# A top-6 mixture of 64 experts after an attention block: experts in an order found on the chip, row counts by rank, weights held for twelve

### What does this kernel compute?

```python
scores  = softmax(h @ gate_w.T)                 # 2048 x 64
w, idx  = top_k(scores, 6);  w /= w.sum(-1)
C       = 2 * ceil(2048 * 6 / 64)               # 384 places for each expert
buf[e, pos] = h[token]                          # the tokens that chose e, in order of arrival
g = buf @ w_gate[e].T;  u = buf @ w_up[e].T     # 256 -> 176
y[token] += w * (silu(g) * u) @ w_down[e].T     # 176 -> 256
out = x + y + shared_swiglu(h)                  # shared hidden width 352
```

### What does the change do?

The experts' counts, until now reduced to their maximum, are ranked on the chip. Experts 0 to 11 keep their places and 256 rows; the other 52 follow in falling order of count, with 2 x 128, 120, 112, 104, 96, 88 and 80 rows for 4, 4, 8, 12, 12, 8 and 4 of them. The numbers of the experts lie in SBUF (`ids`), where SyncE reads each one into a register before it issues a load. Weights are held for twelve experts instead of four; the eight new slots lie in tiles that are free by then (`XB`, `zero`, `SMX`, `VW`), and eight more experts' weights are loaded before the experts start. If a count is above its level's rows, all run with 256 rows and a second pass (`crowded`). The loop of the 64 experts is written out.

```diff
+AHEAD = 12
+LEVELS = ((4, 128), (4, 120), (8, 112), (12, 104), (12, 96), (8, 88), (4, 80))
+HALF = [P] * AHEAD + [h for n, h in LEVELS for _ in range(n)]
+KEY = 1 << 18
...
+        lent = [(XB_flat, k) for k in range(3)] + [(zero[:, :], 0)] + [(SMX[:, :], k) for k in range(3)] + [(VW_flat, 0)]
...
+            def expert_rows(e, j, first, nt, half=P):
+                h = (half + 15) // 16 * 16
+                sp.dma_start(XG[0:h, j, 0:nt, :],
+                             slots[bass.ds(e, 1), first:first + nt * h, :].rearrange("e (p t) r -> p (e t) r", t=nt))\
                   .then_inc(xg_loaded[j], 16)
+            def expert(p):
+                return sp.value_load(ids[0:1, bass.ds(p, 1)], min_val=0, max_val=EX - 1)
...
                 if s == LF + 2:
                     for j in range(UN):
                         weights(j, j)
+                if s == 2 * LF:
+                    for j in range(UN, UN + 3):
+                        weights(j, j)
+                    for t in range(TPE):
+                        sp.wait_ge(tile_zeroed[t], 16 * ZN)
+                    sp.wait_ge(a_ready, 16)
+                    sp.wait_ge(b_ready, 16)
+                    weights(UN + 3, UN + 3)
             steps(step)
+            sp.wait_ge(pt_done, RG * NT)
+            for j in range(UN + 4, UN + 7):
+                weights(j, j)
+            sp.wait_ge(pv_done, RG * NT)
+            weights(AHEAD - 1, AHEAD - 1)
             sp.wait_ge(routed, 1)
...
-            with sp.Fori(0, EX // UN - 1) as i:
-                for j in range(UN):
-                    hold(sp, et_done, i * UN + (j + 1))
-                    hold(sp, idx_ready, i * UN + (j + 1))
-                    expert_rows(i * UN + (j + UN), j, 0, n0)
-                    hold(sp, dn_done, i * UN + (j + 1))
-                    weights(i * UN + (j + UN), j)
...
+                for p in range(EX - UN):
+                    sp.wait_ge(et_done, p + 1)
+                    sp.wait_ge(idx_ready, p + 1)
+                    n = p + UN
+                    expert_rows(n if n < AHEAD else expert(n), n % UN, 0, 2, HALF[n])
+                    if p + AHEAD < EX:
+                        sp.wait_ge(dn_done, p + 1)
+                        weights(expert(p + AHEAD), p % AHEAD)
...
             for p in range(3, NPAIR):
-                if p == NPAIR - 1:
+                if p == 3:
                     pe.wait_ge(macc_ready, NT)
                     pe.wait_ge(gexp_ready, NT)
                     pe.wait_ge(topi_ready, NT)
                     pe.matmul(cnt_ps, ones[:, :], Macc[:, :], start=True, stop=True).then_inc(cnt_done, 1)
+                if p == 4:
+                    pe.wait_ge(rank_ready, 1)
+                    pe.wait_ge(x2t_evac, NT)
+                    pe.matmul(order_ps, expert_col[:, :], at_rank[:, :], start=True, stop=True)
+                    pe.matmul(sorted_ps, count_e[:, :], at_rank[:, :], start=True, stop=True).then_inc(order_done, 1)
...
-                            mm = pe.matmul(PS[:, 2 + q, u * MAIN:u * MAIN + n], W1[:, j, d, u * P:(u + 1) * P],
+                            mm = pe.matmul(PS[:, 2 + q, u * MAIN:u * MAIN + n], W1S[j][:, d, u * P:(u + 1) * P],
                                            XET[:, q, d, 0:n], start=(d == 0), stop=(d == DC - 1))
...
-                        pe.matmul(PS[:, 5 + t, c], HE[:, q, 0, t * P:(t + 1) * P], W2[:, j, 0, :], start=True, stop=False)
+                        pe.matmul(PS[0:h, 5 + t, c], HE[:, q, 0, t * h:(t + 1) * h], W2S[j][:, 0, :], start=True, stop=False)
...
+            def ranks():
+                eye = ident[0:EX, 0:EX]
+                dve.wait_ge(cnt_done, 1)
+                dve.wait_ge(order_const, 1)
+                link(dve.tensor_tensor(diag[:, :], cnt_ps[0:EX, :], eye, ALU.mult))
+                link(dve.tensor_reduce(count_e[:, :], diag[:, :], AX.X, ALU.add))
+                link(dve.scalar_tensor_tensor(out=key_row[:, :], in0=cnt_ps[0:EX, :], scalar=float(EX), in1=tie[:, :],
+                                              op0=ALU.mult, op1=ALU.add))
+                link(dve.tensor_tensor(diag[:, :], key_row[:, :], eye, ALU.mult))
+                link(dve.tensor_reduce(key_col[:, :], diag[:, :], AX.X, ALU.add))
+                link(dve.tensor_scalar(above[:, :], key_row[:, :], key_col[:, 0:1], None, ALU.is_gt))
+                link(dve.tensor_reduce(rank[:, :], above[:, :], AX.X, ALU.add))
+                dve.tensor_scalar(at_rank[:, :], iota_e[0:EX, :], rank[:, 0:1], None, ALU.is_equal).then_inc(rank_ready, 1)
+            def order():
+                dve.wait_ge(order_done, 1)
+                link(dve.tensor_tensor(excess[:, :], sorted_ps, room[:, :], ALU.subtract))
+                link(dve.tensor_reduce(most[:, :], excess[:, :], AX.X, ALU.max))
+                link(dve.tensor_scalar(spill[:, :], most[:, :], 0.0, None, ALU.max))
+                link(dve.tensor_copy(crowded[:, :], spill[:, :]))
+                link(dve.tensor_copy(ids[:, :], order_ps[0:1, :]))
+                dve.tensor_copy(by_rank[:, :], order_ps).then_inc(order_ready, 1)
```

More of the change, by code:

```diff
@@ L224, in build, with w1_home, w2_home @@
         XB = sb("XB", [P, NT, D])
+        XB_flat = XB[:, :, :].rearrange("p t d -> p (t d)")
+        VW_flat = VW[:, :, :, :, :].rearrange("p u n h v -> p (u n h v)")
+        lent = [(XB_flat, k) for k in range(3)] + [(zero[:, :], 0)] + [(SMX[:, :], k) for k in range(3)] + [(VW_flat, 0)]
+        def w1_home(j):
+            if j < UN:
+                return W1[:, j]
+            flat, k = lent[j - UN]
+            return flat[:, k * WSLOT:k * WSLOT + 2 * W1C].rearrange("p (c n) -> p c n", c=DC)
+        def w2_home(j):
+            if j < UN:
+                return W2[:, j]
+            flat, k = lent[j - UN]
+            return flat[:, k * WSLOT + 2 * W1C:(k + 1) * WSLOT].rearrange("p (t d) -> p t d", t=2)
+        W1S = [w1_home(j) for j in range(AHEAD)]
+        W2S = [w2_home(j) for j in range(AHEAD)]
         gkv_loaded, wq_loaded = sem("gkv_loaded"), sem("wq_loaded")
@@ L335, in vw_all, with in_flight, rest_in_flight, has @@
             return 48 * (b // UN + 1) - (16 if b % UN == 0 else 0)
-        def in_flight(engine, step):
-            for j in range(UN):
[L340 to L348, removed]
+        def in_flight(engine, step, even):
+            if not even:
+                for p in range(EX):
+                    step(Step(p))
+                return
+            for p in range(AHEAD):
+                step(Step(p))
+            with engine.Fori(0, EX // AHEAD - 2) as i:
+                for j in range(AHEAD):
+                    step(Step(AHEAD + j, i, AHEAD))
+            for p in range(AHEAD * (EX // AHEAD - 1), EX):
+                step(Step(p))
+        def rest_in_flight(engine, step):
+            with engine.Fori(0, EX // AHEAD) as i:
+                for j in range(AHEAD):
+                    step(Step(EX + j, i, AHEAD))
+            for p in range(EX + EX // AHEAD * AHEAD, 2 * EX):
+                step(Step(p))
+        def has(e, end):
+            return e.i is not None or 0 <= e.off < end
+        def even_half(e):
+            return P
+        def graded_half(e):
+            return HALF[e.off]
+        def home(e):
+            return e.off % AHEAD
+        def adds_before(e, nt):
+            return e.turn(32) if nt == 2 else e.turn(16, 16 * EX // UN)
+        def sums_before(e, nt):
+            return e.times(2) if nt == 2 else e.times(1, EX)
         def quarter(v, q):
@@ L439, in _ @@
[L439 to L446, removed]
-            with sp.Else():
-                sp.wait_ge(ew_loaded[0], 64)
+                expert_rows(j, j, 0, 2)
@@ new lines, in _, with rest @@
+            sp.wait_ge(order_ready, 1)
+            full = sp.value_load(crowded[0:1, 0:1], min_val=0, max_val=T)
+            with sp.If(full > 0):
+                with sp.Fori(0, EX // AHEAD - 1) as i:
+                    for j in range(AHEAD):
+                        hold(sp, et_done, i * AHEAD + (j + 1))
+                        hold(sp, idx_ready, i * AHEAD + (j + 1))
+                        expert_rows(expert(i * AHEAD + (j + UN)), j % UN, 0, 2)
+                        hold(sp, dn_done, i * AHEAD + (j + 1))
+                        weights(expert(i * AHEAD + (j + AHEAD)), j)
+                for p in range(EX - EX % AHEAD - AHEAD, EX - UN):
+                    sp.wait_ge(et_done, p + 1)
+                    sp.wait_ge(idx_ready, p + 1)
+                    expert_rows(expert(p + UN), p % UN, 0, 2)
+                    if p + AHEAD < EX:
+                        sp.wait_ge(dn_done, p + 1)
+                        weights(expert(p + AHEAD), p % AHEAD)
+                def rest(p, j):
+                    hold(sp, idx_ready, p + (EX - UN + 1))
+                    hold(sp, dn_done, p + (EX - UN + 1))
+                    e = expert(p)
+                    expert_rows(e, j % UN, MAIN, 1)
+                    weights(e, j % AHEAD)
```

(121 more changed lines are left out.)

190 lines of the change are left out of this document (100 added, 90 removed).

### Where does the old version spend its time?

How to read it: one execution, slowest core, us unless ns; L and a number is a source line. 1 busy time by engine, 2 the same in 40 slices (tenths; PEclk the granted TensorE clock), 3 DMA queues, 4 the chain that set the end, 5 groups by cost and what they waited for, 6 DMA issues and landing times. The chain is left out here.

```text
span 579.0 us, 14638 instructions
## 1 busy us (share of the span) xinstructions
PE 550.9 (95%) x4263; PEld 452.6 (78%) x4263; DVE 366.1 (63%) x1099; ACT 280.6 (48%) x835; POOL 350.0 (60%) x344
## 2 busy tenths in 40 slices
PE   8799999999999889999999999999999999999791
PEld 7688999989988778877777777777777777777581
DVE  4958889999999866555555555555555555555235
ACT  3897789999998511133333333333333333333210
POOL 4482454666566687036666666666666666666743
PEclk9898999999999899999999999999999999999986
DMA  9999999942222222259999999999999999999485
GB/s 295 399 374 395 403 391 388 317 132 101 94 102 102 81 97 106 88 137 237 236 232 227 228 228 226 221 229 229 233 228 233 228 226 232 219 237 217 47 272 180
DMA packets 75472, 128.09 MB, mean 221 GB/s; under 512 B 15201, under 2 KB 50849, under 8 KB 72353
## 3 DMA queue, kind: packets, MB, share of 16 engines
q0 software_dynamic: 27072, 54.84, 38.0%
q1 hardware_dynamic: 46208, 67.66, 37.9%
q10 hardware_dynamic: 2144, 5.00, 2.3%
HBM read 65.13 MB, written 63.18 MB: 222 GB/s over the span
## 5 line engine op out<-in xcount | busy, mean ns | idle before, releaser
L1671 POOL DMA_INDIRECT acc_a<-YE,dest x64 | 99.6, 1556 | 73.9 <-ACT YE L1114 59.8
L1671 POOL DMA_INDIRECT acc_b<-YE,dest x64 | 99.5, 1554 | 47.8 <-ACT YE L1114 36.0
L846 PE MATMUL PS<-XET,W 128*128 128x256 f32 x512 | 127.4, 392 | 0.0
L1657 POOL DMA_INDIRECT expert_rows<-XR,slot x96 | 95.2, 992 | 52.1 <-issue 27.0
L846 PEld LDWEIGHTS PS<-XET,W 128*128 128x128 f32 x512 | 92.2, 189 | 30.6 <-issue 15.9
L1114 ACT ACTIVATE YE<-PS,wsel 128x256 f32<-128x256 f32 x128 | 53.7, 471 | 101.4 <-PE PS L865 101.4
L1484 DVE TENSOR_TENSOR HE<-SL,PS 128x256 f32<-128x256 f32 x64 | 27.0, 421 | 107.9 <-ACT SL L1102 107.9
L940 ACT ACTIVATE SMX<-SMX,smax 128x112 f32<-128x112 f32 x256 | 75.0, 388 | 3.5 <-DVE smax L1326 3.5
L862 PE MATMUL PS<-W,HE 128*128 128x256 f32 x256 | 65.9, 380 | 1.0 <-ACT YE L1114 1.0
L850 PE MATMUL PS<-XET,W 128*112 128x256 f32 x256 | 65.7, 379 | 0.0
L1102 ACT ACTIVATE SL<-PS 128x256 f32<-128x256 f32 x64 | 24.6, 384 | 79.5 <-PE PS L846 79.5
(11 more groups left out here) (179 smaller groups left out, 894.5 us busy)
## 6 DMA issues: line engine op xcount, KB each, us to landing
expert_rows<-zero POOLq DMA_DIRECT2D x24, 1088.0 KB, 14.1
W<-in_w SPq DMA_DIRECT2D x64, 368.0 KB, 3.4
XG<-expert_rows SPq DMA_DIRECT2D x64, 272.0 KB, 4.2
W<-in_w SPq DMA_DIRECT2D x64, 128.0 KB, 3.3
W<-in_w SPq DMA_DIRECT2D x128, 48.0 KB, 3.3
acc_a<-zero ACTq DMA_DIRECT2D x1, 2048.0 KB, 19.5
acc_b<-zero ACTq DMA_DIRECT2D x1, 2048.0 KB
SMX<-acc_a POOLq DMA_DIRECT2D x4, 512.0 KB, 6.3
```

Source lines behind the costliest of these rows:

```text
L846: mm = pe.matmul(PS[:, 2 + q, u * MAIN:u * MAIN + n], W1[:, j, d, u * P:(u + 1) * P], XET[:, q, d, 0:n], start=(d == 0), stop=(d == DC - 1))
L1657: pool.indirect_dma_start(rows, bass.IndirectOffsetOnAxis(ap=slot[:, d2 % UN, k:k + 1], axis=0), XR[:, d2 % UN, :], None, bounds_check=EX ...
L1671: pool.indirect_dma_start(target, bass.IndirectOffsetOnAxis(ap=dest[:, e.slot, t:t + 1], axis=0), YE[:, e.slot, t, :], None, bounds_check= ...
```

### How fast was the old version?

| | |
|---|---|
| time, median of 3 | 585.93 us (584.12 to 587.23) |
| profiled execution: time, span | 580.76 us, 579.0 us |
| busy in the span: PE, weight loads | 550.9 us (95%), 452.6 us (78%) |
| busy: DVE, ACT, POOL | 366.1 us, 280.6 us, 350.0 us |
| DMA moved | 128.09 MB, mean 221 GB/s |
| mean granted clock of TensorE | 0.981 |

### What did the forecast say?

TensorE, busy without a gap, was taken to pace the 64 experts, its time going by moving columns. 585.9 - 29 (shorter rows) + 4 (DMA) + 2 (ranking) = 563 us, range 552 to 577.

### Did it help?

The edit saved 4.5% of the run time.

| | before | after |
|---|---|---|
| time, median | 586.58 us (584.12 to 588.26, 4 runs) | 557.22 us (556.16 to 559.28, 4 runs) |
| ratio, 95% interval | | 0.9552, 0.9508 to 0.9595 |
| profiled execution: time, span | 580.76, 579.0 us | 556.34, 554.6 us |
| DMA moved | 128.09 MB | 125.95 MB |

A second series gave 557.97 us against 583.53 (0.9574, 0.9530 to 0.9618). The two medians of the table alone would make 0.950; the ratio on record, 0.9552, is nearer to what the second series and the later medians of the kernel before, 584.4 and 583.5 us, give. The kernel is 25 to 29 us faster, and 25 to 26 by the two ratios.

A forecast was written before the change was run, and what follows sets the result against it.

The forecast's parts named there:

- The gate and up products shrink, the down products don't.: Experts' products on TensorE: 12 gate and up records (2.56 us an expert) shrink by 16.4%, 27 us; 8 down records keep 256 columns.
- The transposes give up to 4.5 us, perhaps less because of their weight loads; 29 us in all.: Experts' four transposes on TensorE: up to 4.5 us beside the 27 of gate and up; 29 us taken for both.
- DMA takes back 4 us, being near its limit at 230 GB/s: Experts' loads and adds: with 104-row halves about 1,020 KB, 4.4 us an expert against TensorE's 4.1; 4 us charged.
- Twelve held weight sets absorb part.: Weight loads: eight sets load earlier, at DMA share 0.27 to 0.29, the last twelve experts load none; part of DMA's cost absorbed.
- Ranking costs 2 us.: Shared stage ahead of the experts, TensorE mostly busy there: the ranking chains add about 2 us.
- The strongest way to slower: Experts: row loads queued behind 592 KB weight sets starve TensorE to 4.9 us an expert, about 600 us; slower given 0.07.
- the base: Whole kernel: the time before the change, 585.9 us, from which the forecast's terms were taken.

### Why was the prediction right, and where its terms were off?

The main cause is the one that was forecast. The kernel's experts are paced by TensorE, and its time there goes by columns that move through the array, 0.833 ns each. The change takes 28 x (8192 - 6848) = 37,632 of them out, where 8192 and 6848 are the rows of a half summed over 64 experts: 31.4 us. From the first to the last down product, the stage of the experts, the kernel went from 295.5 to 263.1 and 264.4 us in two profiles. With every expert at 256 rows again and all else of the change kept, the stage took 295.5 us and the time was 585.6 us against 584.4 (ratio 1.0003, 0.9976 to 1.0029), so the rows are the cause. The forecast was 563 us with a range of 552 to 577; measured were 557.2 and, in a second series, 558.0.

- *The gate and up products shrink, the down products don't.* Right: an expert with 80-row halves took 3.57 us, and 28 x 80 + 2048 columns make 3.57.
- *The transposes give up to 4.5 us, perhaps less because of their weight loads; 29 us in all.* Too small for TensorE: 31.4. With the transposes kept at 128 rows and columns the small experts took 3.73 instead of 3.57 us, so the cut came through whole. The Trainium skill ("TensorE: Matmul & The Clock Gate", LDWEIGHTS) has 128 weight columns load in 107 ns whatever the rows. An 80-row transpose moves its columns in 67 ns, and the trace shows no floor at 107. The 24 loads of such an expert, 2,624 weight columns, would come to 2.2 us by the page's rule, as an estimate, and overlap 3.57 us of columns. Yet the 4 us of the transposes never reached the end: kernels with and without them took 558.0 us, since GpSimd's adds of the results were behind.
- *DMA takes back 4 us, being near its limit at 230 GB/s: 4.4 us of loads and adds an expert, where TensorE needs 4.1.* The size was fair, the reason wrong. (1,020 KB of 1,024 bytes would take 4.5 us at that rate, not 4.4.) No wait of TensorE's within the stage is put down to a load in either profile of the changed kernel. With all 256 rows of every expert loaded DMA moved 266 GB/s and the time stayed at 558.0 us. What came back is the adds' delay: reading the sums back began 9.9 and 11.0 us behind the last down product instead of 6.6 and 6.2. It has two sources. Without the loads of W2, the down product's weights, which leaves out part of the computation, the delay was 7.2 us and the time 553.6, so about 3 us come from the adds landing later beside the weights; and GpSimd starts an add every 1.73 to 1.88 us at best, 3.76 us an expert with 88 rows in a half, where TensorE takes 3.76, and 3.46 with 80, where it takes 3.57, so that the delay can hardly shrink there. The Trainium skill ("DMA: Bandwidth & Descriptors", Rules for kernel authors) asks that an accumulate wait for an earlier one on the same bytes. This kernel does so, an expert's adds waiting for those of the expert two before it, and the trace agrees: in 20 of 24 experts with 104 or 96 rows the first add started 0.8 to 0.9 us after that landing. The adds are a chain that a slower landing stretches. Its lag also reached back to TensorE, which the forecast didn't have: VectorE waits for the adds of the expert four before, and where it waited too long its copy of the turned rows came late. That cost TensorE 1.0 us in the changed kernel's second profile, none in the first, and 2.7 us in a kernel that differed in the order of its two branches alone.
- *Twelve held weight sets absorb part.* Hardly: with four, the stage took 265.7 us, 1 to 3 more, with 1.7 us of waits for weights, and the ratio was 0.9592 against 0.9552 and 0.9574, not told apart.
- *Ranking costs 2 us.* Measured 2.8 (from 10.1 to 12.9 us between the last scatter of rows and the first transpose of an expert), but only 0.8 of them can be the ranking's: with the shorter experts put directly behind the test that chooses between them and the pass with 256 rows, it was 10.9. Two us were a jump over the branch that isn't taken.
- *The strongest way to slower, TensorE starved to 4.9 us an expert by loads behind weights in one queue,* was seen only in single experts: 5.5 us once each with the large ones last and in rising order, each with a wait of 1.5 to 1.6 us for rows, and 4.8 once with four weight sets held, with waits for weights. The 4.7 to 5.5 us with large and small in turn and the 4.6 to 4.8 with the branches exchanged were VectorE's late copies behind the adds.

The forecast lay 5 to 6 us above the measurements. Of these, 2.4 are the columns. Another 1 to 3 lie after the start of the reading back, 25.2 and 24.7 us instead of 26.0 and 27.5; the kernel with all rows has 25.0, so it isn't the rows. What shortens it wasn't tested. The 0.8 us more ahead of the experts count the other way. The rest is the base: by the ratios, 585.93 us would give 559.7 and 561.0.

### What carries over to other kernels?

Count the moving columns of every product before pricing shorter rows: where the rows are the stationary side, nothing is saved. Then ask which engine runs next behind the one that gets faster; here GpSimd's two adds an expert, 3.5 to 3.8 us, were already about as long as the smallest experts, so that the cut in the transposes bought nothing. Ask too what a lagging engine holds back: with four slots, adds 9 to 10 us behind stopped VectorE and, through it, TensorE. And put the branch that is usually taken directly behind its test; that took 2 us out of its part here, while the time, 0.9522 against 0.9574, can't be told apart.

### What did the runs show of the hardware?

- A DMA share of 0.98 to 1.04 went with anything from 230 to 266 GB/s in this mix of transfers, with no wait of TensorE's for a load above 0.2 us in those profiles. The share alone named no limit. What weight traffic did show in was the landing of the adds: for 96 rows a median of 5.2 us beside all weight loads and 4.9 without those of W2.
- A jump over a long untaken branch left TensorE idle for 1.97 us, and for 2.02 us at the other end when the branches were exchanged.
- TensorE's matmul records cost 0.833 ns a moving column, the transposes' included, down to 80 columns: an expert of 4,288 columns took 3.57 us, one of 5,632 columns 4.72 (4.69 at that price).
- An indirect add's time on GpSimd didn't follow its rows alone: for multiples of 16 it rose from 1.43 to 1.55 us with the rows, for the others it was 1.57 to 1.60 throughout: 1.55 us with 128 rows, 1.59 with 120, 1.47 with 112, 1.60 with 104, 1.43 with 96, 1.57 with 88, 1.43 with 80. The Trainium skill ("DMA: Bandwidth & Descriptors", Why a DMA increments its semaphore by 16 and not by 1) has a transfer spread over the largest number of engines up to 16 that divides its rows, which would be 13 for 104 and 16 for 96. That the 104-row adds landed in 5.6 us against 5.2 would fit, but they ran at different times beside different loads, and no run separates the two.
